# Keys of x and nine query units: w_hi against x_hi and x_lo as one 512-column operand, the second half added on VectorE

## The chip, the cores and the metric

The kernel runs on the 8 cores of one Trainium2 chip, one batch element on each, with no traffic between the cores. The metric is the device time of the slowest core in microseconds (us). A TensorE instruction (PE in the profile) multiplies a stationary 128x128 operand, loaded by a weight load (PEld), with a moving operand of up to 512 columns, and writes to one of eight PSUM banks of 128 x 512 fp32. VectorE (DVE), ScalarE (ACT), GpSimd (POOL) and the DMA queue of SyncE (SP) run beside it. Each has its own queue, worked off in order, and they meet at semaphores.

## What is computed

For each batch element (x and context 256 x 1024):

```
n   = layernorm(x)
q   = n @ Wq.T                       # 16 heads of 96, in 4 groups that share keys and values
k,v = [context; n] @ Wk.T, Wv.T      # 512 keys, 4 key heads of 96
x1  = x + tanh(g0) * (softmax(q k / sqrt(96)) v) @ Wo.T
m   = layernorm(x1)
h   = relu(m @ up)**2 @ down + top2sum(m @ gate) * (m @ fc1 @ expert) @ fc2
out = x1 + tanh(g1) * layernorm(h, gamma, beta)
```

Every large product is made at more than the precision of one fp32r pass. Both operands are split, a = a_hi + a_lo (a_hi is a rounded to fp32r), and three passes are added: w_hi x_hi + w_hi x_lo + w_lo x_hi.

## The kernel before

All 256 tokens of a core stay in SBUF; weights come in units of 128 x 1024 through a ring of four staging tiles. For each unit ScalarE writes w_hi and GpSimd w_lo (a few are VectorE's). `STEPS` is the order of TensorE's work, written out by hand. `READ_STEPS` and `VECTOR_STEPS` are derived from it and are the orders of ScalarE and VectorE. `bank_plan` gives each job its PSUM bank and counts the fills of the bank. A consumer waits on `full[b]`, and whoever fills the bank next waits on `read[b]`, which the last reader raises.

The steps that matter here, in TensorE's order:

- `kvA`: keys and values of the context, to 29 us. Then `kB` 0 to 2 and `vB`: keys and values of x.
- `q g t`: query unit t (of 3) of head group g; eight chunks kc of 128 rows of the contraction. A unit's bank holds 96 rows of head t and 32 rows of the fourth head. ScalarE copies both parts to `q_hi`, then VectorE subtracts (`lo`, line 772: bank - q_hi) and writes `q_lo`, in two instructions, the second of which raises `read[b]`. `kB` does the same with `k_hi` and `k_lo` (`kv_split`).
- `max g h tt`: the scores of one head and 128 tokens with the hi parts alone (L1093, into bank 3 or 4 in turn), of which VectorE takes the row maximum (`reduce_max`, L898). So every second `max` waits on TensorE until VectorE has read the one two before it. The maxima of group 0 are spread as riders between the chunks of q 0 2 and q 1 0 (`RIDERS`), and the transpose `maxT 0` rides on q 1 1; these three units are those that are left as they are.
- `maxT g`: TensorE transposes the maxima (L1100) and VectorE writes them, negated, into four extra rows of `q_hi` (L903). The first `score` of group g waits for that.
- `score i kt` (L1260 to L1262) and `pv i kt` (L1274 to L1276): the attention of two heads (slot i, two slots to a group) and 128 keys. In the steps of slot i stand score i, pv i-1 and one `max` of the next group, in turn, and between slots the query units two slots ahead. VectorE also works off `sums` (L914, L915) and `weigh` (L941, L943, L944), which scale a finished pv.

`split_product` (L1054 to L1056) issues three 256-column matmuls for each kc, with w_hi on x_hi, w_hi on x_lo and w_lo on x_hi, all into the same 256 columns. `column_product` (L1060, L1061), which the `up` units of the feed-forward part use, issues one matmul of w_hi on x_hi and x_lo as 512 columns and one of w_lo on x_hi onto the first 256. The two halves of the bank are then added by VectorE. `x_hi` and `x_lo` are the two halves of one tile, `x_parts`.

Of the kernel before, what the change touches and what calls it, by code (L numbers as in the profile page):

```python
# [24 lines left out]
F32 = mybir.dt.float32  # L25
# [5 lines left out]
CORES, SEQ, DIM = 8, 256, 1024  # L31
KV, GROUP, HD = 4, 4, 96
# [3 lines left out]
P = 128  # L36
TT = SEQ // P
KC = DIM // P
# [43 lines left out]
def steps_main():  # L82
# [6 lines left out]
    for i in range(SLOTS + 1):  # L89
# [23 lines left out]
        if i in (3, 7):  # L113
# [16 lines left out]
RIDERS = {("q", 0, 2): {2 * n + 1: ("max", 0, n // 2, n % 2) for n in range(4)},  # L130
          ("q", 1, 0): {2 * n + 1: ("max", 0, 2 + n // 2, n % 2) for n in range(4)}, ("q", 1, 1): {2: ("maxT", 0)}}
# [83 lines left out]
BANK = bank_plan()  # L215
# [73 lines left out]
def layer_kernel(nc, x, ctxT, g_x, g_f, w_kv, w_q, w_o, w_fc1, w_exp, w_up, w_down, w_gate, gamma, beta, out):  # L289
    ctx = ExitStack()  # L290
    with ctx:
# [10 lines left out]
        def place(name, shape, dtype, at):  # L302
            return nc.alloc_sbuf_tensor_at(name, shape, dtype, offset=at)

        K = 1024
# [4 lines left out]
        r_o = region(24 * K)  # L310

        x_parts = place("x_parts", [P, 2, KC, SEQ], F32R, r_x)
        x_hi, x_lo = x_parts[:, 0], x_parts[:, 1]
# [3 lines left out]
        k_hi = place("k_hi", [P, KV, 2, SEQ], F32R, r_kv)  # L317
        k_lo = place("k_lo", [P, KV, 2, SEQ], F32R, r_kv + 8 * K)
# [4 lines left out]
        q_hi = [place(f"q_hi{b}", [P, GROUP, SEQ], F32R, r_q + 8 * K * b) for b in range(2)]  # L323
        q_lo = [place(f"q_lo{b}", [P, GROUP, SEQ], F32R, r_q + 8 * K * b + 4 * K) for b in range(2)]
# [18 lines left out]
        c_lo = place("c_lo", [P, KC, SEQ], F32R, r_o + 16 * K)  # L343
        o_hi = place("o_hi", [P, OT, SEQ], F32R, r_o)
        o_lo = place("o_lo", [P, OT, SEQ], F32R, r_o + 12 * K)
        gam = place("gam", [P, DIM], F32, r_o)
        bet = place("bet", [P, DIM], F32, r_o + 4 * K)
        rows = place("rows", [P, TT, DIM], F32, region(8 * K))
# [21 lines left out]
        bank = [ctx.enter_context(nc.psum_tensor(f"bank{b}", [P, HALF], F32)) for b in range(NBANK)]  # L370
# [3 lines left out]
        read = [sem(f"bank_read{b}") for b in range(NBANK)]  # L374
# [35 lines left out]
        def when_read(eng, job):  # L410

            b, n = BANK[job]
            eng.wait_ge(read[b], n)
# [347 lines left out]
        def _(dve):  # L761
            v_ = nc.vector
# [8 lines left out]
            def lo(out_, x32, hi):  # L771
                return v_.tensor_tensor(out_, x32, hi.bitcast(F32), ALU.subtract)  # L772
# [39 lines left out]
            def x_split(job, done):  # L812
# [4 lines left out]
                part = (slice(None), slice(4 * half, 4 * half + 4), slice(tt * P, (tt + 1) * P))  # L817
                lo(x_lo[part], bank[b][:, :].rearrange("p (k s) -> p k s", k=4), x_hi[part]).then_inc(read[b], 1)

            kv_splits = [0]  # L820

            def kv_split(job, src):
                t = job[1]
                kv_splits[0] += 1
                b = when_full(dve, job)
                dve.wait_ge(kv_hi, kv_splits[0])
                if job[0][0] == "k":
                    lo(k_lo[0:HD, t, src, :], bank[b][0:HD, 0:SEQ], k_hi[0:HD, t, src, :])
                    r = slice(32 * t, 32 * t + 32)
                    lo(k_lo[r, 3, src, :], bank[b][HD:P, 0:SEQ], k_hi[r, 3, src, :]).then_inc(read[b], 1)  # L830
                else:
                    lo(v_lo[:, src, t, :, :], bank[b][:, 0:KV * HD].rearrange("p (g d) -> p g d", g=KV),
                       v_hi[:, src, t, :, 0:HD]).then_inc(read[b], 1)
# [26 lines left out]
            for tt in range(TT):  # L860
                dve.wait_ge(x_loaded[tt], 16)
                for h in range(2):
                    op = v_.bn_stats(bn[:, tt, h, :], rows[:, tt, h * HALF:(h + 1) * HALF])
# [15 lines left out]
            for s in VECTOR_STEPS:  # L879
                kind = s[0]  # L880
# [4 lines left out]
                elif kind == "q":  # L885
                    g, t = s[1:]
                    b = when_full(dve, s)
                    dve.wait_ge(q_hi_done, g * HT + t + 1)
                    lo(q_lo[g % 2][0:HD, t, :], bank[b][0:HD, 0:SEQ], q_hi[g % 2][0:HD, t, :])
                    r = slice(32 * t, 32 * t + 32)  # L890
                    lo(q_lo[g % 2][r, 3, :], bank[b][HD:P, 0:SEQ], q_hi[g % 2][r, 3, :]).then_inc(read[b], 1)
                elif kind == "max":
                    g, h, tt = s[1:]
# [3 lines left out]
                    b = when_full(dve, s)  # L897
                    v_.reduce_max(row_max[:, tt * GROUP + h:tt * GROUP + h + 1], bank[b][:, :],  # L898
                                  AX.X).then_inc(read[b], 1)
                elif kind == "maxT":  # L900

                    b = when_full(dve, s)
# [4 lines left out]
                elif kind == "sums":  # L907

                    i = s[1]
                    b = when_full(dve, ("pv", i))  # L910
                    dve.wait_ge(inv_ready, i + 1)
                    r = slice(32 * (i % 2), 32 * (i % 2) + 32)
# [3 lines left out]
                elif kind == "weigh":  # L916

                    i, j = s[1:]
                    g = i // 2
                    b, _ = BANK["pv", i]  # L920
# [7 lines left out]
                    r = slice(32 * j, 32 * j + 32)  # L928
# [3 lines left out]
                    if g == KV - 1:  # L932
                        spare = acc[r, 1, :]
                        v_.scalar_tensor_tensor(heads[j][HD:P, :], spare, -1.0, inv[:, 1, :], ALU.mult, ALU.mult)
                        op = v_.scalar_tensor_tensor(acc[r, 0, :], acc[r, 0, :], -1.0, inv[:, 0, :],
                                                     ALU.mult, ALU.mult)
# [3 lines left out]
                    if i % 2 == 0:  # L940
                        op = v_.scalar_tensor_tensor(o_t[r, 0:2, :], acc[r], -1.0, inv, ALU.mult, ALU.mult)  # L941
                    else:
                        v_.scalar_tensor_tensor(o_t[r, 2, :], acc[r, 0, :], -1.0, inv[:, 0, :], ALU.mult, ALU.mult)  # L943
                        op = v_.scalar_tensor_tensor(o_t[HD:P, j, :], acc[r, 1, :], -1.0, inv[:, 1, :],  # L944
                                                     ALU.mult, ALU.mult)
                    if j == HT - 1:
                        op.then_inc(read[b], 1)
                elif kind == "score" and s[1] >= SLOTS - 2:

                    k = tile_index(*s[1:])  # L950
                    b, _ = BANK[s]
                    dve.wait_ge(p_hi_done, k - POOL_TILES + 1)
                    lo(p_lo[:, k % PRING, :], bank[b][:, :], p_hi[:, k % PRING, :]).then_inc(read[b], 1)
                elif s == ("osplit", KV - 1):
                    for m, (i, t, n) in enumerate(LAST_O):
                        b, _ = BANK["pv", i]
# [3 lines left out]
                elif kind == "oL" and s[3][-1] == OT - 1:  # L960
# [4 lines left out]
                    job = ("oR", tt, h)  # L965
                    b = when_full(dve, job)
# [4 lines left out]
                    op = v_.bn_stats(bn[:, tt, h, :], xs)  # L971
# [5 lines left out]
                elif kind == "gate":  # L977
                    b = when_full(dve, s)
                    v_.tensor_copy(gate_rows[:, :], bank[b][0:2 * EXPERTS, 0:SEQ]).then_inc(read[b], 1)
                elif kind == "gateT":  # L980

                    b = when_full(dve, s)
# [4 lines left out]
                    for tt in range(TT):  # L987
                        op = v_.max(top8[:, tt, :], logits[:, tt, :])
                    link(op)
                    link(v_.tensor_tensor(r_sum[:, :], top8[:, :, 0], top8[:, :, 1], ALU.add))  # L990
                    for tt in range(TT):
                        op = v_.tensor_scalar(r_diag[:, tt * P:(tt + 1) * P], ident[:, :], r_sum[:, tt:tt + 1],
                                              None, ALU.mult)
                    op.then_inc(diag_ready, 1)
                elif kind == "latT":
                    b = when_full(dve, s)
# [4 lines left out]
                elif kind in ("exp", "up"):  # L1001
                    n = T_ORDER[s]
                    b = when_full(dve, s)
# [26 lines left out]
                elif kind == "downL":  # L1030
                    tt, h = s[1:3]
                    b = when_full(dve, ("downR", tt, h))
                    op = v_.bn_stats(bn[:, tt, h, :], bank[b][:, :])
                    if h == 1:
                        statistics(tt, op)
                        halves = [slice(k * HALF, (k + 1) * HALF) for k in range(2)]
                        for k, cols in enumerate(halves):
                            b, _ = BANK["downR", tt, k]
# [10 lines left out]
        def _(pe):  # L1049
            mm = nc.tensor.matmul  # L1050

            def split_product(out_, w, wl, m, ml, first, final):

                mm(out_, w, m, start=first, stop=False)  # L1054
                mm(out_, w, ml, start=False, stop=False)  # L1055
                return mm(out_, wl, m, start=False, stop=final)  # L1056

            def column_product(bank_, w, wl, parts, first, final):

                mm(bank_.rearrange("p (a s) -> p a s", a=2), w, parts, start=first, stop=False)  # L1060
                return mm(bank_[:, 0:SEQ], wl, parts[:, 0, :], start=False, stop=final)  # L1061
# [76 lines left out]
            for s in STEPS:  # L1138
                kind, u = s[0], unit_of(s)
                if kind == "kvA":  # L1140

                    kc = s[1]
                    first, final = kc == 0, kc == KC - 1
                    wh, wl = split_slot(True, U_KV + kc), split_slot(False, U_KV + kc)

                    parts = ((wh, c_hi), (wh, c_lo), (wl, c_hi))
# [12 lines left out]
                    for part, (wp, cp) in enumerate(parts):  # L1159
# [8 lines left out]
                        for t in range(HT) if not first else ():  # L1168
                            b = BANK["kA", t][0]
                            op = mm(bank[b][:, 0:SEQ], wp[:, t * P:(t + 1) * P], cp[:, kc, :], start=start, stop=stop)  # L1170
                            if stop:
                                op.then_inc(full[b], 1)
                        for tt in range(TT):
                            b = BANK["vA", tt][0]
# [6 lines left out]
                elif kind in ("kB", "vB"):  # L1181
# [3 lines left out]
                    b = when_free(s)  # L1185
                    for kc in range(KC):
                        wh, wl = split_slot(True, U_KV + kc), split_slot(False, U_KV + kc)
                        if kind == "kB":
                            c = slice(s[1] * P, (s[1] + 1) * P)
                            op = split_product(bank[b][:, 0:SEQ], wh[:, c], wl[:, c], x_hi[:, kc, :], x_lo[:, kc, :],  # L1190
                                               kc == 0, kc == KC - 1)
                        else:
                            tok = slice(s[1] * P, (s[1] + 1) * P)
                            op = split_product(bank[b][:, 0:KV * HD], x_hi[:, kc, tok], x_lo[:, kc, tok],
                                               wh[:, KW:KVW], wl[:, KW:KVW], kc == 0, kc == KC - 1)
                    op.then_inc(full[b], 1)
                elif kind == "fc1":
# [5 lines left out]
                    for kc in range(KC) if part == 0 else ():  # L1203
                        u, c = half_unit(kc)
# [20 lines left out]
                elif kind in ("q", "up"):  # L1225
# [2 lines left out]
                    b = when_free(s)  # L1228
                    for kc in range(KC):
                        c = slice(kc * P, (kc + 1) * P)  # L1230
                        if kind == "up":
                            op = column_product(bank[b][:, :], wh[:, c], wl[:, c], x_parts[:, :, kc, :],
                                                kc == 0, kc == KC - 1)
                        else:
                            op = split_product(bank[b][:, 0:SEQ], wh[:, c], wl[:, c], x_hi[:, kc, :], x_lo[:, kc, :],
                                               kc == 0, kc == KC - 1)
                        if kc == KC - 1:
                            op.then_inc(full[b], 1)
                        rider = RIDERS.get(s, {}).get(kc)
                        if rider:  # L1240
                            (maximum_tile if rider[0] == "max" else transpose_maxima)(rider)
# [120 lines left out]
```

## Time and profile before

| | |
|---|---|
| median of 3 runs | 315.12 us (300.96, 315.12, 315.70) |
| profiled execution | 300.21 us |
| its span on the slowest core (core 3) | 298.4 us; all cores 297.0 to 298.4 us |
| outside the span | 1.8 us |
| busy: PE, DVE, ACT, POOL | 286.7, 156.2, 169.7, 205.2 us |
| granted TensorE clock, mean of core 3 | 0.996 |

The profile is of one execution, on its slowest core. The ends of matmuls are modelled: a matmul of 256 columns shows 0.28 us, while the next one starts 0.12 us later. Work on TensorE is therefore read from the distance between starts, and a short wait shows as a longer distance, not as idle time. In a timeline each line is a start, a duration, an engine, a line of the code, an operation, its output and inputs with their shapes, and a count where alike instructions that follow each other are merged; what stands in brackets is the idle time before it and what ended that.

### The profile page before, as it was taken

The page shows a single profiled execution, that of the slowest core. Times are in us where ns is not written, and L with a number is a line of the kernel's source. Part 1 is how long each engine was busy: PE and PEld are TensorE (multiplying, and loading weights), DVE is VectorE, ACT ScalarE, POOL GpSimd, SP SyncE. Part 2 cuts the span into 40 slices and gives each one's busy share as a digit, 9 for nine tenths or more (in the row PEclk, how much of TensorE's full clock was granted, in tenths as well). Part 3 has the DMA queues.
Part 4 walks back from the last instruction along what each step waited for, and adds up shares of the span by engine and source line. Part 5 has one row for each costly group of instructions (what it writes and reads, how often), then busy time and mean ns, then how long its engine had stood idle before and what let it go on. Part 6 is the DMA issues. An engine that isn't in the chain of part 4 may idle for free.

```text
span 298.4 us, 4237 instructions; the slowest of 8 cores (297.0 to 298.4 us)
## 1 busy us (share of the span) xinstructions
PE 286.7 (96%) x1571; PEld 245.6 (82%) x1571; DVE 156.2 (52%) x281; ACT 169.7 (57%) x279; POOL 205.2 (69%) x107
## 2 busy tenths in 40 slices
PE   7798999999999999999999999999999999999990
PEld 7687999988988988778888878898888888888780
DVE  5265441874665976976454623597576500000365
ACT  4558944477768788989652561636655644344200
POOL 0456544769788799983979332488899899999600
PEclk9999999999999999999999999999999999999998
DMA  6994270540141041352356184154655666776003
GB/s 167 296 311 148 82 200 17 189 135 35 51 141 52 21 143 66 96 174 91 126 155 168 62 257 148 43 169 149 197 169 192 204 192 193 222 230 201 30 23 119
DMA packets 13509, 42.26 MB, mean 142 GB/s; under 512 B 1840, under 2 KB 3120, under 8 KB 13488
## 3 DMA queue, kind: packets, MB, share of 16 engines
q1 hardware_dynamic: 13200, 41.98, 45.5%
q8 instruction: 13, 0.21, 0.3%
q14 instruction: 8, 0.07, 0.1%
q10 hardware_dynamic: 288, 0.00, 0.0%
HBM read 40.93 MB, written 1.05 MB: 141 GB/s over the span
## 4 chain that ended last, share of the span: by engine, by line
PE 81%; POOL 5%; DMA 5%; ACT 4%; DVE 3%; issue 1%; SPq 1%; DVEq 0%
PE bank L1054 16%; PE bank L1056 16%; PE bank L1055 16%; PE bank L1060 10%; PE bank L1061 5%; DMA w_st<-in_w_kv 5%; PE bank L1093 2%; PE bank L1260 2%; PE bank L1274 2%; PE bank L1261 2%; PE bank L1262 2%; PE bank L1275 2%; PE bank L1276 2%; POOL p_lo L720 2%; POOL w_lo L720 2%; ACT xn L574 1%
## 5 line engine op out<-in xcount | busy, mean ns | idle before, releaser
L720 POOL TENSOR_TENSOR w_lo<-w_st,w_hi 128x1024 fp32r<-128x1024 f32 x57 | 138.0, 2437 | 51.6 <-ACT w_hi L532 51.5
L532 ACT ACTIVATE w_hi<-w_st 128x1024 fp32r<-128x1024 f32 x57 | 59.6, 1052 | 22.8 <-DMA w_st<-in_w_down 13.4
L1060 PE MATMUL bank<-x_parts,w_hi 128*128 128x512 f32 x128 | 45.8, 402 | 0.0
L1061 PE MATMUL bank<-x_parts,w_lo 128*128 128x256 f32 x128 | 35.9, 281 | 0.0
L720 POOL TENSOR_TENSOR p_lo<-t,p_hi 128x512 fp32r<-128x512 f32 x24 | 30.6, 1288 | 4.3 <-ACT p_hi L661 4.2
L1060 PEld LDWEIGHTS bank<-x_parts,w_hi 128*128 128x128 f32 x128 | 24.1, 188 | 6.2 <-POOL w_lo L720 0.3
L1054 PE MATMUL bank<-x_parts,w_hi 128*128 128x256 f32 x96 | 27.3, 285 | 0.0
L1055 PE MATMUL bank<-x_parts,w_hi 128*128 128x256 f32 x96 | 27.1, 282 | 0.0
L1056 PE MATMUL bank<-x_parts,w_lo 128*128 128x256 f32 x96 | 27.1, 282 | 0.0
L898 DVE TENSOR_REDUCE row_max<-bank 128x1 f32<-128x512 f32 x32 | 21.6, 690 | 8.6 <-PE bank L1093 8.1
L1061 PEld LDWEIGHTS bank<-x_parts,w_lo 128*128 128x128 f32 x128 | 24.2, 189 | 0.0
L772 DVE TENSOR_TENSOR extra_lo<-w_st,extra_hi 128x1024 fp32r<-128x1024 f32 x1 | 2.6, 2576 | 40.0 <-ACT extra_hi L532 40.0
L1054 PE MATMUL bank<-w_hi,h_hi 128*128 128x512 f32 x60 | 23.4, 389 | 0.0
L1056 PE MATMUL bank<-w_hi,h_lo 128*128 128x512 f32 x60 | 23.3, 389 | 0.0
L1055 PE MATMUL bank<-w_lo,h_hi 128*128 128x512 f32 x60 | 23.3, 389 | 0.0
L720 POOL TENSOR_TENSOR kvw_lo<-w_st,kvw_hi 128x768 fp32r<-128x768 f32 x6 | 11.0, 1838 | 16.0 <-ACT kvw_hi L532 16.0
L1055 PEld LDWEIGHTS bank<-x_parts,w_hi 128*128 128x128 f32 x96 | 18.3, 191 | 0.6
L704 ACT ACTIVATE bank<-t 128x256 f32<-128x256 f32 x16 | 6.2, 389 | 21.8 <-DVE t L1011 21.8
L1054 PEld LDWEIGHTS bank<-x_parts,w_hi 128*128 128x128 f32 x96 | 18.3, 190 | 0.2
L1056 PEld LDWEIGHTS bank<-x_parts,w_lo 128*128 128x128 f32 x96 | 18.3, 190 | 0.0
L658 ACT ACTIVATE t<-bank 128x512 f32<-128x512 f32 x24 | 14.4, 598 | 6.5 <-PE bank L1262 6.3
L1011 DVE TENSOR_REDUCE t<-bank 128x256 f32<-128x512 f32 x16 | 11.0, 690 | 12.6 <-PE bank L1061 12.5
(193 smaller groups left out, 710.8 us busy)
## 6 DMA issues: line engine op xcount, KB each, us to landing
w_st<-in_w_down SPq DMA_DIRECT2D x20, 512.0 KB, 4.9
w_st<-in_w_up SPq DMA_DIRECT2D x16, 512.0 KB, 4.5
w_st<-in_w_q SPq DMA_DIRECT2D x12, 512.0 KB, 4.3
w_st<-in_w_o SPq DMA_DIRECT2D x12, 512.0 KB, 4.0
w_st<-in_w_kv SPq DMA_DIRECT2D x7, 384.0 KB, 7.6
w_st<-in_w_fc SPq DMA_DIRECT2D x4, 512.0 KB, 4.3
rows<-in_x SPq DMA_DIRECT2D x2, 512.0 KB, 8.9
w_st<-in_w_exp SPq DMA_DIRECT2D x2, 512.0 KB, 6.6
```

Of the source, the lines that this page charges most:

```text
L532: copy = lambda o, i_: nc.scalar.activation(o, i_, ACT.Copy)
L658: nc.scalar.activation(t32[:, k % TRING, :], bank[b][:, :], ACT.Exp, scale=SCALE)
L704: nc.scalar.activation(bank[b][:, 0:SEQ], t32[:, n % TRING, 0:SEQ], ACT.Relu).then_inc(relu_done, 1)
L720: return nc.gpsimd.tensor_tensor(out_, x32, hi.bitcast(F32), ALU.subtract)
L898: v_.reduce_max(row_max[:, tt * GROUP + h:tt * GROUP + h + 1], bank[b][:, :], AX.X).then_inc(read[b], 1)
L1011: v_.reduce_sum(tile, bank[b][:, :].rearrange("p (a s) -> p s a", a=2), AX.X).then_inc(sum_done, 1)
L1054: mm(out_, w, m, start=first, stop=False)
L1055: mm(out_, w, ml, start=False, stop=False)
L1056: return mm(out_, wl, m, start=False, stop=final)
L1060: mm(bank_.rearrange("p (a s) -> p a s", a=2), w, parts, start=first, stop=False)
L1061: return mm(bank_[:, 0:SEQ], wl, parts[:, 0, :], start=False, stop=final)
L1093: mm(bank[b][:, :], q_hi[g % 2][0:HD, h, tt * P:(tt + 1) * P], k_hi[0:HD, g, :, :].rearrange("p c s -> p (c s)"), start=True, stop=True).t ...
```

## The change

The three `kB` units and the nine query units that carry no riders go through `column_product`: two matmuls for each chunk in place of three. The bank then holds w_hi x_hi + w_lo x_hi in its first half and w_hi x_lo in its second. ScalarE still rounds the first half alone to the hi part. VectorE's two subtractions become four instructions, `lo_of_halves`: first half - hi, to a new fp32 tile `lo_part` (two instructions, by rows), a wait of VectorE on its own semaphore, and then second half + `lo_part`, to the lo part (two instructions), the last of which raises `read[b]`. `lo_part` lies on memory that c_lo and later o_lo use. Neither the order of steps nor the banks change.

```diff
--- before.py
+++ after.py
@@ -343,6 +343,7 @@
         c_lo = place("c_lo", [P, KC, SEQ], F32R, r_o + 16 * K)
         o_hi = place("o_hi", [P, OT, SEQ], F32R, r_o)
         o_lo = place("o_lo", [P, OT, SEQ], F32R, r_o + 12 * K)
+        lo_part = place("lo_part", [P, SEQ], F32, r_o + 23 * K)
         gam = place("gam", [P, DIM], F32, r_o)
         bet = place("bet", [P, DIM], F32, r_o + 4 * K)
         rows = place("rows", [P, TT, DIM], F32, region(8 * K))
@@ -817,6 +818,21 @@
                 part = (slice(None), slice(4 * half, 4 * half + 4), slice(tt * P, (tt + 1) * P))
                 lo(x_lo[part], bank[b][:, :].rearrange("p (k s) -> p k s", k=4), x_hi[part]).then_inc(read[b], 1)
 
+            halves_job = [None]
+
+            def lo_of_halves(job, parts):
+
+                b, _ = BANK[job]
+                if halves_job[0]:
+                    when_read(dve, halves_job[0])
+                halves_job[0] = job
+                for low, hi, r in parts:
+                    op = v_.tensor_tensor(lo_part[r, :], bank[b][r, 0:SEQ], hi.bitcast(F32), ALU.subtract)
+                link(op)
+                for low, hi, r in parts:
+                    op = v_.tensor_tensor(low, bank[b][r, SEQ:2 * SEQ], lo_part[r, :], ALU.add)
+                op.then_inc(read[b], 1)
+
             kv_splits = [0]
 
             def kv_split(job, src):
@@ -824,7 +840,11 @@
                 kv_splits[0] += 1
                 b = when_full(dve, job)
                 dve.wait_ge(kv_hi, kv_splits[0])
-                if job[0][0] == "k":
+                if job[0] == "kB":
+                    r = slice(32 * t, 32 * t + 32)
+                    lo_of_halves(job, ((k_lo[0:HD, t, src, :], k_hi[0:HD, t, src, :], slice(0, HD)),
+                                     (k_lo[r, 3, src, :], k_hi[r, 3, src, :], slice(HD, P))))
+                elif job[0] == "kA":
                     lo(k_lo[0:HD, t, src, :], bank[b][0:HD, 0:SEQ], k_hi[0:HD, t, src, :])
                     r = slice(32 * t, 32 * t + 32)
                     lo(k_lo[r, 3, src, :], bank[b][HD:P, 0:SEQ], k_hi[r, 3, src, :]).then_inc(read[b], 1)
@@ -886,6 +906,11 @@
                     g, t = s[1:]
                     b = when_full(dve, s)
                     dve.wait_ge(q_hi_done, g * HT + t + 1)
+                    if s not in RIDERS:
+                        r = slice(32 * t, 32 * t + 32)
+                        lo_of_halves(s, ((q_lo[g % 2][0:HD, t, :], q_hi[g % 2][0:HD, t, :], slice(0, HD)),
+                                         (q_lo[g % 2][r, 3, :], q_hi[g % 2][r, 3, :], slice(HD, P))))
+                        continue
                     lo(q_lo[g % 2][0:HD, t, :], bank[b][0:HD, 0:SEQ], q_hi[g % 2][0:HD, t, :])
                     r = slice(32 * t, 32 * t + 32)
                     lo(q_lo[g % 2][r, 3, :], bank[b][HD:P, 0:SEQ], q_hi[g % 2][r, 3, :]).then_inc(read[b], 1)
@@ -1187,8 +1212,8 @@
                         wh, wl = split_slot(True, U_KV + kc), split_slot(False, U_KV + kc)
                         if kind == "kB":
                             c = slice(s[1] * P, (s[1] + 1) * P)
-                            op = split_product(bank[b][:, 0:SEQ], wh[:, c], wl[:, c], x_hi[:, kc, :], x_lo[:, kc, :],
-                                               kc == 0, kc == KC - 1)
+                            op = column_product(bank[b][:, :], wh[:, c], wl[:, c], x_parts[:, :, kc, :],
+                                                kc == 0, kc == KC - 1)
                         else:
                             tok = slice(s[1] * P, (s[1] + 1) * P)
                             op = split_product(bank[b][:, 0:KV * HD], x_hi[:, kc, tok], x_lo[:, kc, tok],
@@ -1228,7 +1253,7 @@
                     b = when_free(s)
                     for kc in range(KC):
                         c = slice(kc * P, (kc + 1) * P)
-                        if kind == "up":
+                        if kind == "up" or s not in RIDERS:
                             op = column_product(bank[b][:, :], wh[:, c], wl[:, c], x_parts[:, :, kc, :],
                                                 kc == 0, kc == KC - 1)
                         else:
```

## Rows read from the trace of the kernel before

**Rows 1.** The page's part 1: busy us, share of the span, instructions, by engine
```profile
PE 286.7 (96%) x1571; PEld 245.6 (82%) x1571; DVE 156.2 (52%) x281; ACT 169.7 (57%) x279; POOL 205.2 (69%) x107
```

**Rows 2.** Windows, TensorE: stretch, length, busy us (instructions), granted clock, DMA share, GB/s
```profile
29.29:110.00 80.71, 80.67 (x522) 1.00 0.32 98
```

**Rows 3.** Timeline, TensorE: 48 matmuls of split_product; 63 pairs of column_product
```profile
46.24 0.28 PE L1054 MATMUL bank<-x_parts,w_hi 128*128 128x256 f32 x1
...
51.99 0.28 PE L1054 MATMUL bank<-x_parts,w_hi 128*128 128x256 f32 x1
...
213.76 0.40 PE L1060 MATMUL bank<-x_parts,w_hi 128*128 128x512 f32 x1
...
236.02 0.40 PE L1060 MATMUL bank<-x_parts,w_hi 128*128 128x512 f32 x1
```

**Rows 4.** VectorE's groups by shape: count, busy us, mean ns, idle time before
```profile
L772 DVE TENSOR_TENSOR moe_lo<-t,moe_hi 128x256 fp32r<-128x256 f32 x4 | 6.2, 1550 | 0.0
...
L772 DVE TENSOR_TENSOR q_lo<-bank,q_hi 32x256 fp32r<-32x256 f32 x12 | 5.1, 427 | 0.2
L772 DVE TENSOR_TENSOR q_lo<-bank,q_hi 96x256 fp32r<-96x256 f32 x12 | 5.0, 421 | 12.8 <-ACT q_hi L532 12.6
```

**Rows 5.** Timeline, VectorE: a dependent pair, then the end of slot 1
```profile
78.58 0.72 DVE L914 TENSOR_TENSOR bank<-bank,inv_guess 32x512 f32<-32x512 f32 x1 [0.85 <-ACT inv_guess L672]
79.33 0.69 DVE L915 SCALAR_TENSOR_TENSOR neg_inv<-bank,inv_guess 32x512 f32<-32x512 f32 x1
80.19 1.22 DVE L903 TENSOR_TENSOR q_hi<-bank,neg_mask 4x1024 fp32r<-4x1024 f32 x1 [0.17 <-PE bank L1100]
81.44 0.86 DVE L772 TENSOR_TENSOR q_lo<-bank,q_hi 96x256 fp32r<-96x256 f32 x2
...
85.34 0.69 DVE L898 TENSOR_REDUCE row_max<-bank 128x1 f32<-128x512 f32 x1
```

**Rows 6.** Timeline, VectorE: the maxima of group 0
```profile
53.07 0.86 DVE L772 TENSOR_TENSOR q_lo<-bank,q_hi 96x256 fp32r<-96x256 f32 x2 [2.02 <-ACT q_hi L532]
53.96 2.04 DVE L898 TENSOR_REDUCE row_max<-bank 128x1 f32<-128x512 f32 x3
...
61.85 1.22 DVE L903 TENSOR_TENSOR q_hi<-bank,neg_mask 4x1024 fp32r<-4x1024 f32 x1
```

**Rows 7.** Timeline, TensorE: where it meets VectorE or GpSimd
```profile
54.80 0.47 PE L1093 MATMUL bank<-k_hi,q_hi 96*128 96x512 f32 x1
...
87.47 0.40 PE L1093 MATMUL bank<-k_hi,q_hi 96*128 96x512 f32 x1
...
109.37 0.39 PE L1093 MATMUL bank<-k_hi,q_hi 96*128 96x512 f32 x1
...
117.84 0.40 PE L1260 MATMUL bank<-q_hi,k_hi 100*128 100x512 f32 x1
...
125.70 0.39 PE L1262 MATMUL bank<-q_hi,k_lo 96*128 96x512 f32 x1
126.22 0.50 PE L1274 MATMUL bank<-p_hi,v_hi 128*128 128x512 f32 x1
```

**Rows 8.** Windows, VectorE, from the split of q 2 2 to the first maximum of group 3
```profile
93.28:107.65 14.37, 13.82 (x25) 1.00 0.24 80
```

**Rows 9.** Timeline, VectorE: in that stretch
```profile
93.28 0.86 DVE L772 TENSOR_TENSOR q_lo<-bank,q_hi 96x256 fp32r<-96x256 f32 x2 [3.05 <-ACT q_hi L532]
...
107.65 1.29 DVE L898 TENSOR_REDUCE row_max<-bank 128x1 f32<-128x512 f32 x2
```

**Rows 10.** Timeline, VectorE: split of q 3 2 and two maxima of group 3
```profile
115.20 0.86 DVE L772 TENSOR_TENSOR q_lo<-bank,q_hi 96x256 fp32r<-96x256 f32 x2 [0.79 <-ACT q_hi L532]
116.09 1.29 DVE L898 TENSOR_REDUCE row_max<-bank 128x1 f32<-128x512 f32 x2
```

**Rows 11.** Timeline, ScalarE: the hi part for the product at 126.22
```profile
121.14 0.61 ACT L661 ACTIVATE p_hi<-bank 128x512 fp32r<-128x512 f32 x1
```

**Rows 12.** Timeline, GpSimd: the low part for the same product
```profile
124.89 1.28 POOL L720 TENSOR_TENSOR p_lo<-t,p_hi 128x512 fp32r<-128x512 f32 x1
```

## The prediction

> **What bounds the kernel.** I read the table of engines first: TensorE is busy for 286.7 of 298.4 us, VectorE for 156.2 [rows 1]. The windows agree: from 29.29 to 110.00 us, where all twelve changed units lie but one, TensorE shows 80.67 us of work in 80.71, at the full granted clock of 1.00 [rows 2]. So TensorE's stream sets the end, and 1 us taken from it or put into it here is 1 us of the time, unless another engine sets the pace. Whether one does can't be read from busy time, as matmul ends are modelled; it is read from starts that are further apart than the work between them. So the timeline of TensorE came next, for its pace and for the starts that wait, and beside it the timelines of VectorE and GpSimd, to see what ended just before each of these [rows 5 to 7], [rows 9 to 12].
>
> **What TensorE gains.** Between 46.24 and 51.99 us it starts 48 matmuls of two query units: 5.75 / 48 = 0.120 us each, 0.360 for a chunk's three. The `up` units run the new form on the same moving tile: from 213.76 to 236.02 us are 63 chunks, 22.26 / 63 = 0.353 us for the pair [rows 3]. A chunk has 768 columns either way; what goes is one start in three, some 0.007 us. With 8 chunks that is 0.05 us a unit and 0.64 us for 12 units. This is all that the change can give: at most 0.2%.
>
> **What VectorE pays.** A split now takes two instructions of 421 and 427 ns, PSUM and SBUF in, SBUF out [rows 4], 0.86 us as a merged pair. The new one takes four. Phase one has the same shape with an fp32 output, phase two reads the bank's second half and `lo_part`; I price both as the pair. The wait on its own semaphore between them is not in this code before, but `sums` has one: L914 ends at 79.30 and the dependent L915 starts at 79.33, the same 0.03 us as between instructions that don't wait [rows 5]. So a unit costs VectorE 0.86 + 0.03 = 0.89 us more, 10.7 us in all, against 0.64 us gained. Bounds: nothing where VectorE would have idled; all 10.7 us where it never does.
>
> Idle time seems to be on offer: VectorE waits 12.6 us for ScalarE's hi parts ahead of the `q_lo` splits [rows 4]. But idle time ahead of a split hides nothing of it; it is the instructions queued behind the split that are late. Behind a split stand the row maxima, and every second `max` on TensorE waits for one. So I followed VectorE's queue from each changed split to the next instruction for which TensorE waits, with +0.89 us for each split. TensorE follows VectorE by 0.15 us: a maximum starts at 53.96 and takes 0.69 [rows 5, 6], so it ends at 54.65, and the `max` that needs its bank starts at 54.80 [rows 7].
>
> **Keys, q 0 0 and q 0 1.** The keys' splits and that of q 0 0 have nothing pressing behind them. Five units are gained: -0.27 us. The split of q 0 1 starts at 53.07 and is followed without a pause by three maxima [rows 6]. TensorE's third `max`, at 54.80, is already waiting for the first of them. It moves by -0.27 + 0.89 = +0.62 us, and what follows moves with it: VectorE's work from there to `maxT 0`, which ends at 63.07 [rows 6], is fed by that same delayed stream, and the first score waits for it. **Sum so far +0.6.**
>
> **q 1 2, q 2 0 and q 2 1.** Two units gained ahead of the next meeting: -0.1, to +0.52. Then `maxT 1` ends at 81.41 and is followed by q 2 0 (81.44), three weighings, q 2 1 and the first maximum of group 2 at 85.34, without a pause [rows 5]. Its read ends at 86.03; with two dearer splits, at 87.81. The `max` that needs its bank was at 87.47 [rows 7] and now goes at 87.96: +0.49. The gain of q 2 1 vanishes in that wait. **Sum +1.0.**
>
> **q 2 2, q 3 0 and q 3 1.** From the split of q 2 2 at 93.28 to the first maximum of group 3 at 107.65, VectorE is busy for 13.82 of 14.37 us in 25 instructions; the rest is the 0.03 us between them [rows 8]. Nothing is left to take up a delay, so all three splits add up: the maximum at 107.65, read by 108.34 [rows 9], is now read by 108.34 + 3 x 0.89 = 111.01. The `max` at 109.37 [rows 7] goes at 111.16: +1.79, after -0.05 for q 2 2. **Sum +2.75.** This is the largest term.
>
> **q 3 2.** Its split at 115.20 stands ahead of two maxima that end at 117.38 [rows 10]. The second now ends at 118.27, so the second `max` of the next pair starts at 118.42 and the score behind it 0.23 later, at 118.65, not at 117.84 [rows 7]: +0.81, less 0.05. Not all of it counts: the product at 126.22 [rows 7] waits for GpSimd, whose low part ends at 126.17 [rows 12], and the matmul before it started at 125.70, 0.52 us earlier, where a 512-column matmul takes 0.353 - 0.120 = 0.23 us [rows 3]. So 0.28 us is absorbed, as GpSimd moves with the three delays before but not with this one: the hi part that it needs was ready at 121.75 [rows 11], 3.1 us before it began. **Sum +3.2.**
>
> After that no changed instruction is left; the later stages are moved as a whole. So the profiled execution's 300.21 us (298.4 of span and 1.8 around it) becomes 300.2 + 3.2 = **303.4 us**, 1.1% slower.
>
> **Two rules against the rows.** By busy shares VectorE, at 52% [rows 1], has room, yet its queue is full where it matters, 96% of a stretch of 14 us [rows 8]. The Trainium skill (Perfetto Trace Analysis, "Identifying the Most-Contended Engine") says that the engine with the highest occupancy is the one to relieve first, and that for VectorE occupancy is a fair measure of how near it is to its limit; by that the time would be 300.2 - 0.6 = 299.6 us, by the rows it is 303.4.
>
> A subtraction with both inputs in SBUF took 1,550 ns, against 424 for the same 256 columns with one in PSUM [rows 4]. The Trainium skill (SBUF — State Buffer, "Who interferes with whom") says that a VectorE instruction with two SBUF inputs contends with GpSimd's reads, and one with at most one does not; the rows agree, and each new instruction has one input in the bank.
>
> **Rivals.**
> - *Hidden.* VectorE's backlog drains in pauses that I don't count, or a maximum is not what TensorE waits for, so most of the 10.7 us costs nothing: 299.6 us with nothing paid, to 301.7 with half of the sum. For it: the stretch of 80.7 us shows TensorE without a pause so far [rows 2], and only the wait at 54.80 is there already. Against it: the three chains of VectorE without a pause. Chance 0.22.
> - *Slower by over 2%: no slack anywhere.* In the stretch from q 2 2 on, VectorE falls so far behind that `maxT`, `sums` and weighings hold up TensorE and ScalarE too, and the backlog is never made good: 300.2 - 0.6 + 10.7 = 310.3 us. It decides once two thirds of the added work land on TensorE, above 306.2. Against it: VectorE still waits 0.79 us for ScalarE ahead of 115.20 [rows 10]. Chance 0.05.
> - *The port.* If the new instructions were held up by GpSimd as in the 1,550 ns row, each would cost 1.1 us more; even ten such cases would pass 306.2 us and put it near 313. Against it: 24 `q_lo` instructions average 421 and 427 ns beside a GpSimd that is busy most of the time [rows 4]. Chance 0.03.
> - *Faster by over 2%.* A 512-column matmul would have to save 6 us in 96 chunks, 63 ns each, nine times what rows 3 show. Chance 0.02.
>
> **Numbers.** The forecast, between 301.7 and 306.2 us, has 0.68. Chances: faster by over 2% 0.02, within 2% 0.90, slower by over 2% 0.08; 2% is about what a measurement of this kernel can tell from no change. At the level of the profiled execution I expect 299.6 to 306.2 us, which takes in the hidden case. The runs shown, however, lie at 300.96, 315.12 and 315.70 us: the profiled one is 0.25% under the lowest and 4.7% under the median. Nothing in the change decides at which of the two levels a run falls; at the upper one the same 1.1% gives 319. So the range goes from 299.6 to 319 us, and the point is that of the lower level.
>
> **What would show it.** TensorE's chunks in kB and the nine units at 0.353 us; four VectorE instructions of about 0.42 us per unit, 0.03 us apart; starts of L1093 that wait in the riders of q 0 2 (0.9 us) and in slots 2 and 4 (0.5 and 1.8 us), each right after a maximum has ended. I am wrong if those waits are missing, if the new instructions take over 0.5 us, or if a pause of VectorE takes up the backlog ahead of slot 4.

## The result, and the profile after

| | before | changed |
|---|---|---|
| median of 6 runs each | 301.54 us | 306.01 us |
| profiled execution, span of its slowest core | 298.4 us | 303.8 us |
| busy PE, DVE | 286.7, 156.2 us | 289.0, 166.9 us |

The changed kernel takes 1.0153 times as long, 95% interval 1.0138 to 1.0168: 4.5 us more, where 3.2 us were forecast. Some executions of either kernel run 3.5 to 5% longer with a lower clock on one die; the medians take them in, the ratios leave them out.

The page of the changed kernel (its slowest core is core 5), its table of engines and the first line of the chain that ended last:

```profile
PE 289.0 (95%) x1475; PEld 243.3 (80%) x1475; DVE 166.9 (55%) x305; ACT 169.9 (56%) x279; POOL 205.7 (68%) x107
...
PE 73%; DVE 13%; DMA 5%; ACT 4%; issue 3%; POOL 1%; SPq 1%; DVEq 0%
```

Against [rows 1], TensorE has 96 matmuls fewer and yet 2.3 us more of busy time. VectorE has 24 instructions more and 10.7 us more. The new instructions make up 10.2 us of that; most of the rest is three splits of the context at the start (`c_lo`, 3.6 us against 2.9), so that the agreement with the forecast's 10.7 us, which counts the pauses too, is in part chance. VectorE now holds 13% of the chain, where it held 3% before. Its four instructions, by shape (line, operation, shapes, count, busy us, mean ns, idle time before):

```profile
L833 DVE TENSOR_TENSOR q_lo<-bank,lo_part 32x256 fp32r<-32x256 f32 x9 | 3.8, 427 | 0.1
L833 DVE TENSOR_TENSOR q_lo<-bank,lo_part 96x256 fp32r<-96x256 f32 x9 | 3.8, 421 | 0.3
L830 DVE TENSOR_TENSOR lo_part<-bank,q_hi 96x256 f32<-96x256 f32 x9 | 3.8, 421 | 10.9 <-ACT q_hi L533 10.8
...
L830 DVE TENSOR_TENSOR lo_part<-bank,k_hi 32x256 f32<-32x256 f32 x3 | 1.3, 430 | 0.0
```

Each costs what one of the old pair cost [rows 4], so GpSimd doesn't hold them up. What TensorE waits for, from the list of its waits (us in total, times, the longest):

```profile
PE bank L1118 <- DVE row_max L923: 3.0, 4, 1.6
...
PE bank L1079 <- DVE p_lo L773: 0.4, 1, 0.4
```

Line 1118 is the `max` of line 1093 before. Four waits for a row maximum, 3.0 us of standing still in all, are new, and one for a low part. To see where they lie I take core 3, the core of the rows before: its `kB` starts at 29.29 us in both executions, so that starts can be compared directly. Its TensorE timeline in the changed kernel:

```profile
55.37 0.47 PE L1118 MATMUL bank<-k_hi,q_hi 96*128 96x512 f32 x1 [0.66 <-DVE row_max L923]
...
88.42 0.47 PE L1118 MATMUL bank<-k_hi,q_hi 96*128 96x512 f32 x1 [0.38 <-DVE row_max L923]
...
112.09 0.47 PE L1118 MATMUL bank<-k_hi,q_hi 96*128 96x512 f32 x1 [1.57 <-DVE row_max L923]
...
122.18 1.07 PE L1118 MATMUL bank<-k_hi,q_hi 96*128 96x512 f32 x2 [0.41 <-DVE row_max L923]
123.08 0.40 PE L1285 MATMUL bank<-q_hi,k_hi 100*128 100x512 f32 x1
...
133.10 0.50 PE L1079 MATMUL bank<-w_hi,o_hi 128*128 128x512 f32 x1 [0.40 <-DVE p_lo L773]
```

Set beside [rows 7]:

| place | before | after | moved by | forecast, sum so far |
|---|---|---|---|---|
| third `max` of group 0 (riders) | 54.80 | 55.37 | +0.57 | +0.6 |
| third `max` of group 2 (slot 2) | 87.47 | 88.42 | +0.95 | +1.0 |
| third `max` of group 3 (slot 4) | 109.37 | 112.09 | +2.72 | +2.75 |
| score after the last `max` (slot 5) | 117.84 | 123.08 | +5.24 | +3.5, before 0.28 is absorbed |

The first three rows agree with the forecast to 0.06 us. Between the third and the fourth 2.52 us are lost, where 0.76 was forecast. Behind the wait of 1.57 us the clock falls. Core 5 shows it, on TensorE's timeline:

```profile
110.26 0.40 PE L1301 MATMUL bank<-p_lo,v_hi 128*128 128x512 f32 x1
112.23 0.61 PE L1118 MATMUL bank<-k_hi,q_hi 96*128 96x512 f32 x1 [1.57 <-DVE row_max L923]
112.64 0.63 PE L1285 MATMUL bank<-q_hi,k_hi 100*128 100x512 f32 x1
113.06 0.63 PE L1286 MATMUL bank<-q_lo,k_hi 96*128 96x512 f32 x1
...
115.20 0.63 PE L1118 MATMUL bank<-k_hi,q_hi 96*128 96x512 f32 x1
115.62 0.48 PE L1085 MATMUL bank<-x_parts,w_hi 128*128 128x512 f32 x1
```

Seven steps from 112.64 to 115.62 make 0.426 us for a 512-column matmul, where 0.233 was usual: 512 columns in 0.426 us are the rate of 1.2 GHz, not of 2.4. The windows of this stretch give the granted clock (stretch, length, busy us and instructions, clock, DMA share, GB/s); core 1 is one of the five undisturbed cores, and cores 3, 4 and 5 are the three others:

```profile
core 1: us, PE busy (x), PEclk, DMA share, GB/s
112.23:116.00 3.77, 3.77 (x21) 1.00 0.02 4
...
core 3: us, PE busy (x), PEclk, DMA share, GB/s
112.23:116.00 3.77, 3.77 (x11) 0.59 0.00 0
...
core 4: us, PE busy (x), PEclk, DMA share, GB/s
112.23:116.00 3.77, 3.77 (x13) 0.55 0.02 4
...
core 5: us, PE busy (x), PEclk, DMA share, GB/s
112.23:116.00 3.77, 3.77 (x10) 0.55 0.02 4
```

On core 1 the wait is as long, and the clock stays. By the scores of slot 5, cores 0, 1, 2, 6 and 7 are 3.5 us later than before, counted from the start of their own `kB`, and cores 3, 4 and 5 are 5.0 to 5.2 us later. The fall costs each of the three 1.5 us.

What it costs the kernel can't be read from this execution alone, as the time is that of the slowest core and core 6 is nearly as late for another reason (windows, TensorE; spans of the cores):

```profile
core 6: us, PE busy (x), PEclk, DMA share, GB/s
9.90:16.80 6.90, 6.25 (x24) 0.51 0.93 281
...
core 5: 303.8 us, clock 0.983
core 6: 303.7 us, clock 0.983
```

Core 6 lost its clock at the start, reaches `kB` only at 30.99 us, keeps the clock behind the wait in slot 4, and ends 0.1 us before core 5. A later experiment, in which the wait is filled, gives the price. Such a fall at the start is not new. In the kernel before, core 2 shows it among waits of TensorE of 0.77, 0.24 and 0.58 us between 6.7 and 9.9 us:

```profile
core 2: us, PE busy (x), PEclk, DMA share, GB/s
9.80:13.20 3.40, 3.31 (x13) 0.50 0.95 311
```

### The profile page after: what moved, and what is told of

Read it like the earlier page. It is cut to its first block, busy times and chain, and to the rows that moved or that the text cites. A ratio compares the mean times of both kernels' runs of the same rounds, so it can differ in the third digit from the quotient of the medians.

```text
span 303.8 us, 4070 instructions; the slowest of 8 cores (301.3 to 303.8 us)
## 1 busy us (share of the span) xinstructions
PE 289.0 (95%) x1475; PEld 243.3 (80%) x1475; DVE 166.9 (55%) x305; ACT 169.9 (56%) x279; POOL 205.7 (68%) x107
## 4 chain that ended last, share of the span: by engine, by line
PE 73%; DVE 13%; DMA 5%; ACT 4%; issue 3%; POOL 1%; SPq 1%; DVEq 0%
PE bank L1085 15%; PE bank L1079 12%; PE bank L1081 12%; PE bank L1080 12%; PE bank L1086 8%; DMA w_st<-in_w_kv 5%; PE bank L1118 2%; DVE lo_part L830 2%; DVE o L966 2%; DVE row_max L923 2%; DVE q_lo L833 2%; ACT xn L575 1%; PE bank L1285 1%; PE bank L1286 1%; PE bank L1287 1%
## 5 line engine op out<-in xcount | busy, mean ns | idle before, releaser
L1085 PE MATMUL bank<-x_parts,w_hi 128*128 128x512 f32 x200 | 71.6, 400 | 0.0
L1086 PE MATMUL bank<-x_parts,w_lo 128*128 128x256 f32 x200 | 56.1, 280 | 0.0
L1085 PEld LDWEIGHTS bank<-x_parts,w_hi 128*128 128x128 f32 x200 | 37.7, 189 | 9.2 <-POOL w_lo L721 0.3
L1086 PEld LDWEIGHTS bank<-x_parts,w_lo 128*128 128x128 f32 x200 | 37.9, 189 | 0.3
L1036 DVE TENSOR_REDUCE t<-bank 128x256 f32<-128x512 f32 x16 | 11.1, 691 | 12.6 <-PE bank L1086 12.5
L533 ACT ACTIVATE q_hi<-bank 96x256 fp32r<-96x256 f32 (+1 forms) x24 | 9.1, 380 | 14.7 <-PE bank L1086 8.0
L1118 PE MATMUL bank<-k_hi,q_hi 96*128 96x512 f32 x32 | 13.3, 422 | 3.1 <-DVE row_max L923 3.0
L662 ACT ACTIVATE p_hi<-bank 128x512 fp32r<-128x512 f32 x24 | 14.3, 595 | 0.0
L830 DVE TENSOR_TENSOR lo_part<-bank,q_hi 96x256 f32<-96x256 f32 (+1 forms) x18 | 7.7, 425 | 11.1 <-ACT q_hi L533 10.8
L563 ACT ACTIVATE rstd<-mv,eps 128x1 f32<-128x1 f32 x6 | 1.7, 289 | 21.1 <-DVE mv L794 21.1
L1285 PE MATMUL bank<-q_hi,k_hi 100*128 100x512 f32 x32 | 13.4, 419 | 0.0
```

The source lines that it names most:

```text
L533: copy = lambda o, i_: nc.scalar.activation(o, i_, ACT.Copy)
L662: nc.scalar.activation(p_hi[:, k % PRING, :], bank[b][:, :], ACT.Exp, scale=SCALE).then_inc(read[b], 1)
L1118: mm(bank[b][:, :], q_hi[g % 2][0:HD, h, tt * P:(tt + 1) * P], k_hi[0:HD, g, :, :].rearrange("p c s -> p (c s)"), start=True, stop=True).t ...
L1285: mm(bank[b][:, :], kh[0:AUG], qh[0:AUG], start=True, stop=False)
```

## The experiments

**The theory.** VectorE's longer splits stand ahead of the row maxima; TensorE waits for these; and where it stands still longest, the granted clock falls on some cores and takes 1.5 us more on them. **The rivals.** The loss lies in TensorE itself (the 512-column form is slow in these places, or its denser stream brings the clock down); the clock falls for a reason other than the wait; VectorE is short of time as such, so that no order would help.

**TensorE's half alone.** VectorE keeps its two subtractions; the second half of the bank, w_hi x_lo of the twelve units, is computed and left out of the result.

```diff
                 for low, hi, r in parts:
-                    op = v_.tensor_tensor(lo_part[r, :], bank[b][r, 0:SEQ], hi.bitcast(F32), ALU.subtract)
-                link(op)
-                for low, hi, r in parts:
-                    op = v_.tensor_tensor(low, bank[b][r, SEQ:2 * SEQ], lo_part[r, :], ALU.add)
+                    op = v_.tensor_tensor(low, bank[b][r, 0:SEQ], hi.bitcast(F32), ALU.subtract)
```

> TensorE's 512-column form in all 12 units, but VectorE's two old subtractions only: the second half of the bank is never added, so w_hi x_lo of these units is left out. Theory (VectorE's longer queue delays the maxima that TensorE waits for, and the granted clock falls after the longest of these waits): no new waits of TensorE, no fall of the clock near 112 us, 0.05 us gained a unit, 301.5 - 0.6 = 300.9 us, ratio 0.998. Rival (the loss lies in TensorE itself: the 512-column matmuls in kB and q are slower there than in the up units, or their denser stream makes the clock fall): 305 us or more, ratio 1.012 to 1.015, with the clock at 0.55 to 0.6 near 112 us on some cores.

Measured: ratio 0.9973 [0.9951, 0.9995], 299.63 us against 300.50. The clock is 1.00 from 29 to 140 us on all cores, and the list of TensorE's waits names VectorE nowhere behind 29 us. The form of the products costs nothing; it gains 0.8 us by the ratio, whose interval (0.15 to 1.5 us) takes in 0.64 too. By the scores of slot 5, counted from `kB`, the eight cores are 0.8 to 1.0 us earlier than before. The timeline of TensorE shows where more than 0.64 comes from (the first and the last chunk of the keys' three units):

```profile
30.68 0.39 PE L1082 MATMUL bank<-x_parts,kvw_hi 128*128 128x512 f32 x1
...
38.66 0.39 PE L1082 MATMUL bank<-x_parts,kvw_hi 128*128 128x512 f32 x1
```

23 chunks in 7.98 us are 0.347 us each, 0.013 less than three 256-column matmuls, twice the gain that the `up` units promised [rows 3]. The three keys' units alone give 0.31 us.

**VectorE's half alone.** TensorE as before; the second pair of instructions repeats the first one's subtraction.

```diff
-                            op = column_product(bank[b][:, :], wh[:, c], wl[:, c], x_parts[:, :, kc, :],
-                                                kc == 0, kc == KC - 1)
+                            op = split_product(bank[b][:, 0:SEQ], wh[:, c], wl[:, c], x_hi[:, kc, :], x_lo[:, kc, :],
+                                               kc == 0, kc == KC - 1)
...
-                        if kind == "up" or s not in RIDERS:
+                        if kind == "up":
...
-                    op = v_.tensor_tensor(low, bank[b][r, SEQ:2 * SEQ], lo_part[r, :], ALU.add)
+                    op = v_.tensor_tensor(low, bank[b][r, 0:SEQ], hi.bitcast(F32), ALU.subtract)
```

> TensorE as before (three 256-column matmuls a chunk), but VectorE's four instructions with the wait between them in all 12 units; the second pair repeats the subtraction of the first, so each instruction has the same shape and one input in PSUM. Theory: the same waits of TensorE as in the changed kernel without its gain: some 0.9 us at the third maximum of group 0, 0.5 in slot 2, 1.8 in slot 4, 0.8 in slot 5, and the lower clock behind the one in slot 4 on some cores; 305.5 to 307 us, ratio 1.014 to 1.018. Rival (the loss lies in TensorE): 301.5 us, ratio 1.000.

Measured: ratio 1.0195 [1.0161, 1.0228], 306.39 us; a little above what I gave, though its interval reaches 1.016. The waits for a row maximum are the same 3.0 us in four. The clock falls on six cores of eight now, two of which are shown with one that keeps it (windows; columns as above):

```profile
core 2: us, PE busy (x), PEclk, DMA share, GB/s
112.00:116.00 4.00, 3.39 (x21) 1.00 0.02 4
...
core 4: us, PE busy (x), PEclk, DMA share, GB/s
112.00:116.00 4.00, 3.75 (x11) 0.57 0.02 4
core 5: us, PE busy (x), PEclk, DMA share, GB/s
112.00:116.00 4.00, 3.48 (x9) 0.59 0.00 0
```

So the whole loss, the fall of the clock included, comes from VectorE's added instructions, with not one 512-column matmul in these units. That ends the first rival.

**A shorter wait.** Of the three lengthened splits that add up ahead of slot 4, one, with its product, is put back.

```diff
+OLD = [('q', 2, 2)]
...
-                    if s not in RIDERS:
+                    if s not in RIDERS and s not in OLD:
...
-                        if kind == "up" or s not in RIDERS:
+                        if kind == "up" or (s not in RIDERS and s not in OLD):
```

> The changed kernel with q 2 2 alone put back (three matmuls, two subtractions). Theory: VectorE reaches the first maximum of group 3 by 0.89 us earlier, so the wait of TensorE in slot 4 falls from 1.57 us of idle time to about 0.7, near the 0.65 of the wait in the riders, behind which the clock stayed at 1.00. So 0.9 us come back and with them the 1.5 us that the lower clock costs: about 303.6 us, ratio 1.007. Rival (the clock falls behind any wait, or for a reason other than the length of this one): only 0.9 us come back, 305.1 us, ratio 1.012, and some cores still show 0.55 to 0.6 after the wait.

Measured: ratio 1.0092 [1.0060, 1.0124], 303.39 us. The list of waits:

```profile
PE bank L1121 <- DVE row_max L926: 2.3, 4, 0.9
```

The longest wait is 0.9 us now, not 1.6, and the clock is 1.00 from 108 to 118 us on all eight cores. The ratio lies between the two expectations and its interval reaches both. What decides is the granted clock, and the cores: by the scores of slot 5 they are 2.6 to 2.8 us later than before, with none at 5. Of 0.9 us taken out of VectorE's queue, the cores that had lost their clock got back 2.3 to 2.5 us, and the others 0.8 to 0.9.

**The wait filled.** Everything as in the changed kernel, but TensorE works through most of the wait: six 512-column matmuls go into a free bank, and nothing reads their results.

```diff
+                if job[1:] == (3, 1, 0):
+                    when_read(pe, ("pv", 2))
+                    for _ in range(6):
+                        mm(bank[BANK["pv", 2][0]][:, :], q_hi[1][0:HD, 0, 0:P],
+                           k_hi[0:HD, 3, :, :].rearrange("p c s -> p (c s)"), start=True, stop=True)
                 b = when_free(job)
```

> The changed kernel, but ahead of the third maximum of group 3, where TensorE waits longest, it issues six 512-column matmuls of hi parts into a free bank, whose results nothing reads: 6 x 0.233 = 1.4 us of work inside a wait of 1.57 us. Theory (the clock falls because TensorE stands still there): the start of that maximum doesn't move, the granted clock stays at 1.00 behind it on all cores, and the slowest core gets 1.5 us back: 304.5 us, ratio 1.010. Rival (the fall has another cause, such as the load of the die or the place in the span): the same 306.0 us as the changed kernel, ratio 1.015, with the lower clock on some cores.

Measured: ratio 1.0110 [1.0083, 1.0137], 303.84 us. TensorE's timeline, with the six matmuls merged in one line (L1120):

```profile
110.11 0.40 PE L1306 MATMUL bank<-p_lo,v_hi 128*128 128x512 f32 x1
110.35 1.55 PE L1120 MATMUL bank<-k_hi,q_hi 96*128 96x512 f32 x6
111.98 0.50 PE L1123 MATMUL bank<-k_hi,q_hi 96*128 96x512 f32 x1
112.32 0.39 PE L1290 MATMUL bank<-q_hi,k_hi 100*128 100x512 f32 x1
112.55 0.39 PE L1291 MATMUL bank<-q_lo,k_hi 96*128 96x512 f32 x1
```

The third `max` still has to wait for VectorE: it starts 1.87 us behind the product at 110.11, against 1.97 in the changed kernel. But the next matmuls are 0.23 us apart, and the clock is 1.00 from 108 to 118 us on all eight cores. By the scores of slot 5 all eight are 3.3 to 3.6 us later than before, with none at 5. Nearly the same delay with work in it costs 1.3 us less (1.0153 - 1.0110 of 301 us); the ends of the two intervals leave room for 0.0 to 2.6 us. The mean clocks of the other executions point the same way: of the cores in the executions behind each ratio, 25 of 40 show 0.990 or less in the changed kernel and 11 of 32 with VectorE's half alone, but 3 of 32 with the wait filled, 3 of 24 with the shorter wait and 17 of 104 in the kernel before, run beside them (falls at the start count in all of these). So it is the standing still that lowers the clock in slot 4. That ends the second rival.

**VectorE's order changed.** The low parts of a query unit are wanted only two slots later, so three of the splits can stand behind a maximum.

```diff
+    for unit, after in ((("q", 2, 1), ("max", 2, 0, 0)), (("q", 3, 0), ("max", 3, 0, 0)), (("q", 3, 1), ("max", 3, 0, 1))):
+        s.remove(unit)
+        s.insert(s.index(after) + 1, unit)
     return s
```

> All 12 units of the changed kernel as they are; only VectorE's order is changed: the splits of q 2 1, q 3 0 and q 3 1 are put behind one maximum each (max 2 0 0, max 3 0 0, max 3 0 1), since their low parts are wanted only two slots later. Theory: the waits of TensorE in slots 2 and 4 (0.5 and 1.8 us) are gone, and with them the fall of the clock; the wait in the riders and the one in slot 5, ahead of which nothing is moved, stay with some 0.9 us each, against 0.9 us gained by TensorE: about 302 us, ratio 1.004, clock 1.00 throughout from 30 to 140 us. Rival (VectorE is short of time as such, and the delay only turns up at the next wait): 304 us or more, ratio above 1.010.

Measured: ratio 1.0039 [1.0028, 1.0051], 301.72 us. The list of waits:

```profile
PE bank L1121 <- DVE row_max L926: 1.1, 2, 0.6
...
PE bank L1082 <- DVE p_lo L776: 0.4, 1, 0.4
```

The two waits in slots 2 and 4 are gone and the clock is 1.00 from 29 to 140 us on every core, with the same VectorE work as in the changed kernel. That ends the last rival: VectorE has the time, it was the order that cost. What is left are the riders and slot 5, where nothing was moved.

**The same order, with the two other units put back.** The order above, and `OLD = [('q', 0, 1), ('q', 3, 2)]` as in the third experiment.

> The same order of VectorE, and the two units whose splits stand ahead of the remaining waits (q 0 1 and q 3 2) put back to three matmuls and two subtractions; the three keys' units and seven query units keep the new form. Theory: no wait of TensorE is left that the kernel before doesn't have, so the gain of ten units comes through: 0.7 us, ratio 0.998. Rival (VectorE is short of time as such): slower than before, ratio 1.003 or more.

Measured: ratio 0.9983 [0.9965, 1.0000], 299.95 us against 300.59. TensorE's waits, all of them:

```profile
PE bank L1206 <- DVE kvw_lo L779: 1.8, 1, 1.8
PE bank L1104 <- POOL ident L739: 1.5, 1, 1.5
PE bank L1206 <- ACT kvw_hi L539: 0.5, 1, 0.5
PE bank L1201 <- POOL kvw_lo L727: 0.4, 2, 0.2
```

None of them is for a row maximum; they belong to the start of the kernel, where keys and values of the context are made. Ten of the twelve units keep the new form, and it gives some 0.5 us. It is the fastest of the versions that compute everything, but its interval ends at 1.0000, so a gain over the kernel before is barely shown.

## Why the prediction was right and wrong

It gave 303.4 us, 1.1% slower, and the measured 306.01 us is 1.5% slower. The direction and the waits held; the size did not, and the interval excludes the 1.1%, because a cost that stood nowhere in the sum came on top of the longest wait.

- *What VectorE pays*, 0.89 us a unit: held, the wait between the pairs included. The new instructions take 421 to 430 ns and are 0.03 us apart, as the `sums` pair was [rows 5].
- *Where it is paid.* The row maxima named were those that TensorE waited for, and on core 3 the first three moved by +0.57, +0.95 and +2.72 us (forecast +0.6, +1.0, +2.75). Following VectorE's queue behind each split gave this; the 12.6 us of idle time ahead of the splits kept none of these maxima from being late. Behind the keys it was otherwise, as the forecast had it: no wait of TensorE there names VectorE.
- *q 2 2, q 3 0 and q 3 1* is the step that failed. It priced the wait in slot 4 at its length, +1.79 us, and took it for granted that TensorE goes on at the clock of 1.00 that the rows before show [rows 2]. After a wait of that length the clock was half on three cores of eight for over 3 us, which adds 1.5 us on each of them; the filled wait puts it at 1.3 us of the kernel's time. No row before showed TensorE standing still for so long in this stretch. The start of the kernel before did show a core at half clock among waits (core 2, above). So the cost should have stood in the sum as unknown, with an upper bound. The experiments with the shorter and with the filled wait show the term.
- *What TensorE gains*, 0.64 us (0.58 if its rows are not rounded on the way), was too small: 0.8 us by the ratio of TensorE's half alone, since the keys' units run at 0.347 us a chunk on most cores. Core 3, where the sums fit so well, ran them at 0.353 in this execution, as the forecast had it; on the seven other cores q 0 0 starts 0.3 us early, where core 3 has 0.12, and the first three sums are 0.2 us lower. That the sums fit to 0.06 us is therefore in part the luck of having read core 3.
- *q 3 2*: the score behind its wait moved by 1.0 us on cores with a steady clock, not by 0.76, and the 0.28 us counted as absorbed by GpSimd was given back at once. VectorE's queue behind that split runs on to the low parts of slot 6, and an output product (133.10 above) waits 0.4 us for a bank that one of these still reads. "After that no changed instruction is left" was true, but the delay still had a meeting ahead of it. Together, cores with a steady clock are 3.5 us later, not 3.2.
- *The rivals.* "Hidden" and "no slack anywhere" are both refuted by the moves above. "The port" is refuted by 421 to 430 ns, as the Trainium skill (SBUF — State Buffer, "Who interferes with whom") has it for one SBUF input. The engine with 52% of busy time held up the one with 96%, at four places. The rule of the most-contended engine (the Trainium skill, Perfetto Trace Analysis, "Identifying the Most-Contended Engine"), as the prediction read it, gave 299.6 us; the measurement decides against it here.

## What to carry to other kernels

Where a change takes a little work from the full engine and gives more to a half-idle one, judge it in the queue of the half-idle one: follow it from each lengthened instruction to the next one that the full engine waits for, and count the instructions between that have no pause. If the result isn't urgent, put it behind the urgent ones: here the order alone turned a loss of 1.5% into one of 0.4%, and with two units left out into no loss at all. And a new wait of TensorE can cost more than its length: behind 1.57 us here came a stretch at half the clock on some cores, of which the slowest counts. Behind 0.9 us none came, and filling the wait kept it away.

## What was not expected of the hardware

In slot 4, a TensorE that had been at 2.4 GHz since `kB` was granted 1.2 GHz after it had stood still for 1.57 us: on three cores of eight in one execution and on six of eight in another with the same wait, and on none after 0.9 us or when all but some tenths of the wait were filled with matmuls. The Trainium skill (TensorE: Matmul & The Clock Gate, "Why this matters for your kernels") warns that idle gaps between bursts of matmuls bring the clock back to half. The traces agree with that; but the gap that the page names as the limit is longer than the 1.57 us measured here, and the measurement decides. How long a wait is safe isn't settled by these runs, as several shorter waits close together stood before the fall at the start. Why some cores keep the clock behind the same wait wasn't tried and stays open. The 0.347 us for a chunk of the keys against 0.353 for one of the `up` units wasn't explained either; the tile of the weights alone doesn't decide it, as core 3 of the changed kernel ran the same keys at 0.353.
